# A new order of steps on three engines, with the values' projection as a step of its own

**Profiler page.** How to read it: one execution, slowest core, us unless ns; L and a number is a source line. 1 busy time by engine, 2 the same in 40 slices (tenths; PEclk the granted TensorE clock), 3 DMA queues, 4 the chain that set the end, 5 groups by cost and what they waited for, 6 DMA issues and landing times.

```text
span 1082.4 us, 11801 instructions; the slowest of 8 cores (1038.2 to 1082.4 us)
## 1 busy us (share of the span) xinstructions
PE 911.3 (84%) x3922; PEld 550.5 (51%) x3922; DVE 758.6 (70%) x825; ACT 791.6 (73%) x1062; POOL 649.0 (60%) x647
## 2 busy tenths in 40 slices
PE   1056899999999999899999999999999999999940
PEld 1023555555555555555555555555555557555510
DVE  2245878786868688887878788878787855677740
ACT  1666779797969698989797979878787843478840
POOL 4477676766666767786767687767676510433300
PEclk9996788787878789988878899878788999999975
DMA  9999999999989899999999999999899342589998
GB/s 286 340 341 344 343 343 337 334 328 308 325 267 329 290 327 304 338 340 337 335 336 314 326 315 333 342 321 323 305 321 312 118 168 97 222 265 276 338 361 323
DMA packets 25468, 330.48 MB, mean 305 GB/s; under 512 B 2624, under 2 KB 3648, under 8 KB 5824
## 3 DMA queue, kind: packets, MB, share of 16 engines
q1 hardware_dynamic: 25408, 329.73, 90.4%
HBM read 296.17 MB, written 33.55 MB: 305 GB/s over the span
## 4 chain that ended last, share of the span: by engine, by line
PE 51%; POOL 11%; issue 11%; DVE 10%; DMA 7%; ACT 2%; POOLq 2%; SPq 2%; DVEq 0%; ACTq 0%
PE ps L855 14%; POOL slots L355 9%; DMA slots<-item 7%; PE ps L862 7%; PE ps L1135 7%; DVE slots L580 6%; PE ps L923 5%; PE ps L911 4%; PE ps L896 4%; PE ps L949 3%; PE ps L1097 2%; PE ps L940 2%; SPq L276 1%; PE ps L875 1%; ACT slots L467 1%
## 5 line engine op out<-in xcount | busy, mean ns | idle before, releaser
L442 ACT ACTIVATE slots<-slots 128x4096 uint8<-128x4096 f32 x128 | 474.9, 3714 | 26.3 <-DMA slots<-item 26.3
L355 POOL TENSOR_TENSOR slots<-slots 128x2048 f32<-128x2048 f32 x95 | 428.9, 4537 | 42.0 <-DMA slots<-item 37.5
L580 DVE TENSOR_REDUCE slots<-slots 128x256 f32<-128x2048 f32 (+1 forms) x128 | 361.3, 2828 | 32.8 <-POOL slots L355 32.8
L855 PE MATMUL ps<-slots 128*128 128x512 f32 x512 | 292.1, 700 | 6.0 <-POOL slots L391 6.0
L855 PEld LDWEIGHTS ps<-slots 128*128 128x128 f32 x512 | 104.2, 220 | 108.2 <-issue 92.1
L467 ACT ACTIVATE slots<-ps,neg_max 128x256 f32<-128x256 f32 x256 | 118.0, 476 | 49.8 <-DVE neg_max L634 34.6
L862 PEld LDWEIGHTS ps<-slots 128*128 128x128 f32 x512 | 111.0, 217 | 84.7 <-issue 75.2
L862 PE MATMUL ps<-slots 128*128 128x256 f32 x512 | 151.6, 425 | 0.0
L642 DVE COPY slots<-ps 128x1024 f32<-128x1024 f32 x64 | 78.2, 1222 | 47.8 <-PE ps L923 27.3
L634 DVE TENSOR_REDUCE neg_max<-ps 128x4 f32<-128x1024 f32 x64 | 78.3, 1223 | 46.7 <-PE ps L896 46.5
L816 DVE TENSOR_TENSOR slots<-slots,ps 128x1024 f32<-128x1024 f32 x64 | 77.3, 1220 | 22.9 <-ACT ps L559 20.6
(11 more groups left out here) (100 smaller groups left out, 972.4 us busy)
## 6 DMA issues: line engine op xcount, KB each, us to landing
slots<-item SPq DMA_DIRECT2D x139, 2048.0 KB, 14.6
out<-slots SPq DMA_DIRECT2D x14, 2048.0 KB, 29.0
out<-slots SPq DMA_DIRECT2D x8, 512.0 KB, 20.5
slots<-w_qkv_t SPq DMA_DIRECT2D x1, 3072.0 KB, 27.2
wp_n<-w_proj SPq DMA_DIRECT2D x1, 1024.0 KB, 20.7
con<-tables SPq DMA_DIRECT2D x1, 460.0 KB, 3.6
```

Of the source, the lines that this page charges most:

```text
L355: pool.tensor_tensor(paired_rows[m % 2].rearrange("p (a r w) -> p a r w", r=2, w=W), rows[:, :, 0:2, :], rows[:, :, 2:4, :], ALU.add)\
L442: act.activation(junk[:, n % 2, :], slots[:, s, :], ACT.Square, bias=slots[:, s, 0:1], scale=-1.0, accum_out=sumsq[:, b % 2, t:t + 1]).the ...
L580: dve.tensor_reduce(dst, src, AX.XY, ALU.add).then_inc(pooled_done, 1)
L855: last = pe.matmul(bank(lc), lhsT=pooled[:, t, lc * P:(lc + 1) * P], rhs=w_t[:, t, 0:2 * TD], start=(t == 0), stop=(t == TILES - 1), skip_ ...
```

**Timings so far.**

- time, median of 2 runs: 1094.56 us (1091.93 to 1097.19)
- the profiled execution: 1084.26 us, span of its slowest core 1082.4 us
- spans of cores 0 to 7: 1043.1, 1038.2, 1078.2, 1082.4, 1067.8, 1063.3, 1074.7, 1070.5 us
- mean granted clock of cores 0 to 7: 0.914, 0.899, 0.850, 0.847, 0.851, 0.870, 0.833, 0.851
- busy, slowest core: PE 911.3 (84%), ACT 791.6 (73%), DVE 758.6 (70%), POOL 649.0 us (60%)
- chain that ended last, by engine: PE 51%, POOL 11%, issue 11%, DVE 10%, DMA 7%
- transfers, slowest core: best slice 344 GB/s; slices 9 to 31 of 40: 267 to 342 GB/s

**Reference program.**

```
xr  = gn(x).reshape(b, c, 16, 4, 16, 4).mean(axis=(3, 5))       # group norm, 32 groups; 4x4 mean
qkv = einsum('bchw,oc->bohw', xr, w_qkv)                        # 1024 -> 3 * 256
q, k, v = to_heads(split(qkv, 3, axis=1))                       # 8 heads of 32, 256 positions
q, k = l2norm(q), l2norm(k)
attn = softmax(einsum('bhld,bhmd->bhlm', q, k) * temperature)
out  = einsum('bhlm,bhmd->bhld', attn, v)                       # 256 channels, 16x16
out  = resize(out, (b, 256, 64, 64), 'bilinear')
out  = einsum('bchw,oc->bohw', out, w_proj)                     # 256 -> 1024
out  = (out - out.mean((0, 2, 3))) * rsqrt(out.var((0, 2, 3)) + 1e-5) * bn_gamma + bn_beta
return x + out                                                  # x: (16, 1024, 64, 64) float32
```

**Change tried.** The step `qkv(b, t)` becomes two, `project_qk(b, t)` and `project_v(b, t)`, with the same matmuls; a finished item's values have a semaphore of their own (`v_done`), and the next item's first value product waits until VectorE has copied the last one's out (`v_copied`). The steps of a turn are put in a new order on TensorE, VectorE and ScalarE. GpSimd's function for the group norm is cut in three, which it calls in the order of before. The last turns, which are not shown here, are written out with the same two steps in place of `qkv`.

```diff
+VALUES_FIRST = (0, TILES - 1)
+COUNTED = TILES - 1
...
-            for b in range(B):
+            for b in range(B - 1):
                 a, c = b - 1, b - 2
                 square(b, 0)
                 if c >= 0:
                     exps(c, 2)
+                    exps(c, 3)
                 square(b, 1)
-                if c >= 0:
-                    exps(c, 3)
                 square(b, 2)
                 square(b, 3)
+                square(b, 4)
                 if a >= 0:
                     square_qk(a)
-                if a < B - 2:
-                    square(b, 4)
-                if a >= 0:
                     root_norms(a)
-                if a == B - 2:
-                    square(b, 4)
                 if c >= 0:
                     copy_gram(c)
                     copy_attention(c)
@@ -516,29 +547,43 @@
                 if a >= 0:
                     copy_qk(a)
                 square(b, 6)
-                if 0 <= a < B - 2:
+                if a >= 0:
                     exps(a, 0)
                 square(b, 7)
-                if 0 <= a < B - 2:
+                if a >= 0:
                     exps(a, 1)
-            a, c = B - 1, B - 2
-            exps(c, 0)
-            exps(c, 1)
...
-                wait(dve, qkv_done, n - TILES + 1)
+                if t < COUNTED:
+                    wait(dve, qkv_done, (b - 1) * COUNTED + t + 1)
+                else:
+                    wait(dve, qk_done, b * LC)
...
             def copy_v(a):
-                dve.wait_ge(qkv_done, (a + 1) * TILES)
-                dve.tensor_copy(v_sb, bank(2).rearrange("p (l n) -> p l n", l=LC))
+                dve.wait_ge(v_done, a + 1)
+                dve.tensor_copy(v_sb, bank(2).rearrange("p (l n) -> p l n", l=LC)).then_inc(v_copied, 1)
...
-            for b in range(B):
+            for b in range(B - 1):
                 a, c = b - 1, b - 2
                 if c >= 0:
                     round_max(c, 1)
+                    copy_e(c, 0)
                 pool_tile(b, 0)
-                if c >= 0:
-                    copy_e(c, 0)
+                if a >= 0:
+                    chunk_dev(a, 1)
+                if c >= 0:
                     round_max(c, 2)
-                if a >= 0:
-                    chunk_dev(a, 1)
-                if c >= 0:
                     copy_e(c, 1)
                 if a >= 0:
                     chunk_var(a, 1)
@@ -709,71 +756,89 @@
                 if c >= 0:
                     output_copy(c)
                 chunk_sums(b, 0)
-                if b < B - 1:
-                    if c >= 0:
-                        normalise(c)
-                    chunk_dev(b, 0)
-                    if a >= 0:
-                        norms_qk(a)
-                        copy_v(a)
-                    if c >= 0:
-                        centre(c)
-                    chunk_var(b, 0)
-                    pool_tile(b, 4)
-                    if a >= 0:
-                        scale_qk(a)
-                    if c >= 0:
-                        add_cov(c)
-                    pool_tile(b, 5)
-                else:
+                chunk_dev(b, 0)
+                if c >= 0:
+                    normalise(c)
+                if a >= 0:
+                    copy_v(a)
+                chunk_var(b, 0)
+                if a >= 0:
                     norms_qk(a)
-                    normalise(c)
-                    chunk_dev(b, 0)
-                    copy_v(a)
-                    chunk_var(b, 0)
+                if c >= 0:
+                    centre(c)
+                if a >= 0:
                     scale_qk(a)
-                    centre(c)
-                    pool_tile(b, 4)
-                    pool_tile(b, 5)
+                pool_tile(b, 4)
+                if c >= 0:
                     add_cov(c)
-                    chunk_sums(b, 1)
-                    chunk_dev(b, 1)
-                    chunk_var(b, 1)
+                pool_tile(b, 5)
                 if a >= 0:
                     round_max(a, 0)
                 pool_tile(b, 6)
                 pool_tile(b, 7)
-                chunk_sums(b, len(chunks(b)) - 1)
+                chunk_sums(b, 1)
...
-            def qkv(b, t):
+            def project_qk(b, t):
                 pe.wait_ge(xn_ready, b * TILES + t + 1)
                 if t == 0:
                     if b == 0:
@@ -857,13 +922,25 @@
                                      skip_group_check=True)
                     if t == TILES - 1:
                         last.then_inc(qk_done, 1)
+                if t == 0:
+                    last.then_inc(qkv_done, 1)
+
+            def project_v(b, t):
+                pe.wait_ge(xn_ready, b * TILES + t + 1)
+                if t == 0:
+                    if b == 0:
+                        pe.wait_ge(w_landed, 16)
+                    wait(pe, v_copied, b)
                 for lc in range(LC):
 
                     last = pe.matmul(bank(2)[:, lc * TD:(lc + 1) * TD],
                                      lhsT=pooled[:, t, lc * P:(lc + 1) * P],
                                      rhs=w_t[:, t, 2 * TD:3 * TD], start=(t == 0 and lc == 0),
                                      stop=(t == TILES - 1), skip_group_check=True)
-                last.then_inc(qkv_done, 1)
+                if t == TILES - 1:
+                    last.then_inc(v_done, 1)
+                if t not in VALUES_FIRST:
+                    last.then_inc(qkv_done, 1)
 
...
-            for b in range(B):
+            for b in range(B - 1):
                 a, c = b - 1, b - 2
                 if c >= 0:
                     scores(c, 1)
                     turn_e(c, 0)
                 if a >= 0:
-                    qkv(a, 3)
+                    project_qk(a, 3)
+                if c >= 0:
+                    mix(c, 0)
+                if a >= 0:
+                    group_means(a, 1)
                 if c >= 0:
                     scores(c, 2)
                     turn_e(c, 1)
-                    mix(c, 0)
-                if a >= 0:
-                    group_means(a, 1)
+                if a >= 0:
+                    project_v(a, 3)
                     group_vars(a, 1)
-                if c >= 0:
+                    group_sums_read(a, 1)
+                if c >= 0:
+                    mix(c, 1)
                     scores(c, 3)
                     turn_e(c, 2)
-                    group_sums_read(a, 1)
-                    mix(c, 1)
-                if a >= 0:
-                    qkv(a, 4)
-                    qkv(a, 5)
+                if a >= 0:
+                    project_qk(a, 4)
+                    project_v(a, 4)
                 if c >= 0:
                     mix(c, 2)
                     turn_e(c, 3)
                 if a >= 0:
-                    qkv(a, 6)
+                    project_qk(a, 5)
+                    project_qk(a, 6)
+                    project_v(a, 5)
                 if c >= 0:
                     mix(c, 3)
                 if a >= 0:
-                    qkv(a, 7)
+                    project_v(a, 6)
+                    project_v(a, 7)
                 if c >= 0:
                     turn_output(c)
                 group_means(b, 0)
+                if a >= 0:
+                    project_qk(a, 7)
+                group_vars(b, 0)
                 if c >= 0:
                     position_mean(c)
-                    if b < B - 1:
-                        gram_product(c)
-                group_vars(b, 0)
-                if c >= 0:
-                    if b == B - 1:
-                        gram_product(c)
+                    gram_product(c)
                     turn_back(c)
-                    if b < B - 1:
-                        covariance(c)
-                if 0 <= a < B - 2:
+                project_v(b, 0)
+                if c >= 0:
+                    covariance(c)
+                if a >= 0:
                     turn_qk(a)
-                qkv(b, 0)
-                if 0 <= a < B - 2:
+                project_qk(b, 0)
+                if a >= 0:
                     scores(a, 0)
-                if b < B - 1:
-                    qkv(b, 1)
-                    qkv(b, 2)
-            a, c = B - 1, B - 2
-            covariance(c - 1)
-            turn_qk(c)
-            qkv(a, 1)
+                project_qk(b, 1)
+                project_qk(b, 2)
+                project_v(b, 1)
+                project_v(b, 2)
...
```

More of the change, by code:

```diff
@@ L200, in program @@
         var_ready, xn_ready = sem("var_ready"), sem("xn_ready")
-        qk_done, qkv_done = sem("qk_done"), sem("qkv_done")
+        qk_done, v_done, v_copied = sem("qk_done"), sem("v_done"), sem("v_copied")
+        qkv_done = sem("qkv_done")
         qk_squared, qk_scaled, qk_turned = sem("qk_squared"), sem("qk_scaled"), sem("qk_turned")
@@ L297, in _ @@
             reload(STREAM)
-            sp.wait_ge(qkv_done, B * TILES)
+            sp.wait_ge(qk_done, B * LC)
             reload(STREAM + 1)
@@ L357, in pair_rows, with chunk_stats @@
```

(261 more changed lines are left out.)

1 line of the change is left out of this document (removed).

**Estimate beforehand.** TensorE's ordered list was taken to bound the slowest core's loop, transfers close behind. Gaps worth about 37 us, capped by transfers at 36 us, less new waits and incomplete clock recovery, left about 32 us: 1062 us, between 1036 and 1094.

**Outcome.** Run time went down by 3.0%.

The new kernel took 1055.61 us (median of 11 runs, 1053.92 to 1062.45) beside 1091.0 us of the kernel before (10 runs, 1081.36 to 1107.83): ratio 0.970, 95% interval [0.965, 0.974], 3.0% faster. Ratios, and the times given with the experiments, leave out the runs in which one die was over 1% longer than the other at a lower clock, and those over 1.5% above the same kernel's fastest.

What follows compares the result with a forecast made beforehand.

Steps and rivals of the forecast that it cites:

- the three gaps: TensorE's waits each turn: 1.02 us before variance product, 0.64 before position mean, 1.20 before turning queries and keys; mostly covered.
- the bound: Loop on the slowest core: TensorE's ordered list, busy 343.84 of 366 us on core 3, with transfers close behind.
- cap the gain: Loop transfers: 315 and 327 GB/s against 341 in the best slices, worth 21 and 15 us, 36 us together.
- worth their length in every one of 13 turns: Full turns of the loop: covering the gaps saves up to 2.86 us a turn, about 37 us over 13.
- the clock was to fall on cores that have gaps: TensorE in the loop: a gap costs its own length and probably slower matmuls behind it; no separate size.
- its own moved step: Scores, transposes, value product before variances; last query/key product before position mean; scaling before pooling tile 4; each gap mostly covered.
- way to the other side: At the turn: later query/key product delays squaring, root, scaling; 1.5 us more over 13 turns, 1115 us; over 2% slower: 0.08.
- The tail: After the loop: it keeps its order and gives next to nothing.

**Why the prediction was right on the time, and where its reasons were not.**

**The main cause.** In stretches where TensorE was granted 0.81 of its full clock, a turn of the loop took 52.6 us in the old order (53.9 us with a short drop to 0.50 in it) and 49.0 us in the new one, which is the time that the transfers of one item need at their 342 GB/s. The new order closes the three gaps of the old one, and value products stand where TensorE would then wait for other engines: TensorE was busy 48.75 of 49.0 us, with a single wait of 0.25 us. With the same new order but the values projected beside the queries and keys again, the three gaps stayed closed, 3.24 us of waits opened at other places, and the turns at that clock were 52.6 to 55.1 us. The second turn of the loop, at 0.79 to 0.81 in both traces, went from 52.6 to 53.9 us down to 49.0 to 49.6 us on all eight cores. On the core that was slowest before (core 3), the second to fourteenth turns add up to 683.7 us before and 643.4 us after; 40.3 us shorter, of which 37.4 us are left in its span (1082.4 to 1045.0 us).

**What stays open.** The sums over thirteen turns do not compare turns at one clock. Eight of the thirteen turns were at a mean clock of 0.82 or less before, one in the new trace. The eight took 431.2 us; at the 49.0 to 50.2 us that turns of the new order took at 0.81, in its first trace and in a later one, they would take 392 to 402 us, so the order alone is worth 30 to 39 of the 40.3 us, an estimate. But the old order's turns took mostly 48 to 51 us where the clock was higher, so fewer turns at 0.81 would have saved about as much with no new order. No run shows whether the new order is granted 0.81 less often, or met it less often by chance.

**Right: the time and the bound.** The forecast was 1062 us, 3% faster; measured were 1055.6 beside 1091.0 us. It let the transfers cap the gain, and they do: the loop now moves 336 to 346 GB/s all through, and at 0.81 TensorE's list, 48.75 us, has come down to the length of an item's transfers. The Trainium skill's page "HBM Reference" (Specifications (TRN2)) gives about 358 GB/s for a core whose neighbour streams too; by it a turn could be 46.9 us for the 16.78 MB of an item, an estimate. The trace has 342 to 346 GB/s, and turns of 48 to 50 us.

**Right: the three gaps close.** TensorE's waits of 1.02 us before the group variances, 0.64 us before the position mean and 1.20 us before the queries and keys are turned are all gone from the new kernel's turn at 0.81. Counted from the start of the matmul before each gap to the start of the one behind it, less what that step takes without a gap, they cost 1.10, 0.79 and 1.50 us, 3.4 us of the 3.6 us that a turn got shorter. The prediction had 2.86 us, as it took the idle time alone.

**Wrong: the gaps were to be worth their length in every one of 13 turns.** At the full clock they were worth nothing: the old order had turns of 48.1 us there, at the transfers' rate, and in the new kernel 12 more products in a turn, 5.4 us at that clock, left the turn at 49.4 us. In the slower stretches each gap was worth more than its length. That 2.86 us times 13 came near the measured gain is luck: two errors met, too many turns (thirteen, where the slowest core happened to spend eight at a mean clock of 0.82 or less) and too little in each (2.86 us, where a turn at 0.81 got 3.6 us shorter and one with a drop 4.9 us). In a later job, where three runs of the kernel before took 1048 to 1058 us, the new one was at 0.995 of it, interval [0.986, 1.003]. So the gain should be 3% only where 0.81 is granted for much of the loop; this is argued, as no trace of the kernel before was taken there.

**Half right: the clock was to fall on cores that have gaps, and the matmuls behind a gap to be slower.** Of the short drops to 0.50 it holds: the old order's turn at 0.81 is 1.3 us longer with one in it, and the new order's turn without a gap has none. The new kernel's turns at the full clock hold more idle time than the old ones, 4 to 8 us against 4 to 7, since TensorE now outruns the transfers, and its clock drops to 0.50 in such waits. One of them, before the group means, on core 0:

```profile
500.43 0.59 PE L900 MATMUL ps<-gs,con 128*128 128x4 f32 x2 [2.86 <-POOL gs L369]
500.88 3.76 PE L920 MATMUL ps<-slots 128*128 128x512 f32 x4
...
511.71 1.88 PE L920 MATMUL ps<-slots 128*128 128x512 f32 x4
```

The same four products take 3.76 us at 1.2 GHz and 1.88 us at 2.4 GHz. This costs nothing while the turn has time to spare. The 0.81, between those two levels, is another matter, and there the forecast was wrong: it came to several cores in one stretch of time, while core 0, with the same list of steps, had only short drops. Two of them in the trace before (425 to 462 and 470 to 560 us on core 4, then 470 to 560 us on core 5):

```profile
425.00:462.00 37.00, 32.06 (x160) 20.54 (x160) 31.35 (x38) 35.01 (x53) 26.45 (x35) 1.00 1.00 343
470.00:560.00 90.00, 84.85 (x347) 51.72 (x345) 71.82 (x77) 74.45 (x109) 61.97 (x63) 0.81 1.00 332
```

```profile
470.00:560.00 90.00, 85.33 (x349) 51.98 (x347) 71.70 (x77) 73.58 (x103) 60.60 (x60) 0.81 0.98 321
```

Core 4 had been at the full clock just before, with 32 of 37 us busy. What brings it on was not settled here, nor whether the new order meets it less often. The Trainium skill's page "TensorE: Matmul & The Clock Gate" (Part 1, Seeing it yourself) states a limiter that takes a whole die to 13/16 of the clock, which is 0.81. The level agrees with the traces, the whole die does not: between 460 and 826 us of the trace before, core 0 had a mean of 0.95 and core 3, on the same die, 0.83.

**Wrong: the gaps were to close one by one.** The forecast gave each gap its own moved step and added them up. With the new order on VectorE and ScalarE alone the kernel took 1092 us beside 1057 to 1069 us; with the new list on TensorE alone 1118.4 beside 1064.6 us, 4.9% slower. Each half moved the waits to places that only the other half covers: up to 3.84 us before the mixing of values, 1.96 us before the scores, 1.99 us before the covariance. The forecast's way to the other side, a longer chain of squaring, root and scaling with 1.5 us more of waiting in a turn, did not come about: in the whole change there is no wait before the queries and keys are turned. With TensorE's new list alone there were 1.43 to 1.92 us just ahead of that place, but for the next item's normalised tile and not for the scaling. In the whole change VectorE gives the variance back early enough to cover this.

**Not foreseen: the clock after the loop.** The tail was to give next to nothing, and no run shows that its order did otherwise. But on the slowest core of the new trace (core 0) the last two turns ran at a mean clock of 0.81, and took 58.8 and 37.8 us beside 50.0 and 34.2 us of the same core before. Between 826 and 960 us its clock was 0.82; cores 4 and 5, at 1.00 there, ended at 1038.0 and 1033.8 us, core 0 at 1054.1. The last of these turns takes that long in the kernel before too where 0.81 is granted: 37.3 us on its cores 6 and 7.

**What to carry to other kernels.**

Measure the turn of a loop apart for each granted clock before putting a price on a gap: under the transfers' floor a gap is free, and where TensorE's list is the longest it costs its full length and more. Cut a step that nothing waits for at once (here the values) into pieces, and put one piece in front of each wait for another engine; taking the same work out of the list gave only half of its length back. An order across engines is one thing: half of a good one was 2.6% (one run) and 4.9% slower than the old.

**What the runs showed of the hardware.**

A granted clock of 0.81 holds through whole turns of work without a gap (48.75 us busy of 49.0 us), so a busy TensorE did not lift it there. In the traces it comes to neighbouring cores in pairs, and mostly lasts about 160 us at a time: in the trace before from 466 to 626 us on cores 2 and 3 and from 608 to 769 us on core 6, with core 7 a microsecond later; in the later run of the new kernel from 243 to 403 us on cores 2 and 3, while its other cores were not at 0.81 at all. With 12 products more in a turn, TensorE's idle time at the full clock went to 3.3 us and the drops to 0.50 vanished: twelve turns in a row on six cores are at 1.00, where the new kernel has drops in most turns. That did not make the turn shorter: 49.4 to 49.5 us but for one or two, against a mean of 49.0 us over the same turns of the new kernel's core 0.
